# Where the last expert's down-projections stand in a two-layer attention and mixture-of-experts kernel

**Profiler page.** One profiled execution on the slowest core, in us unless ns is written; L12 is line 12 of the kernel. 1 busy time (PEld: TensorE's weight loads), 2 busy tenths in 40 slices (PEclk: granted clock), 3 DMA queues, 4 the chain that ended last, 5 costly groups with the idle time before them and its releaser, 6 DMA issues.

```text
span 2107.4 us, 31897 instructions
## 1 busy us (share of the span) xinstructions
PE 1917.6 (91%) x12224; PEld 1199.5 (57%) x12224; DVE 1281.6 (61%) x3097; ACT 1132.0 (54%) x2141; POOL 269.0 (13%) x401
## 2 busy tenths in 40 slices
PE   3978999989999899988999999998999989998687
PEld 1656666446664566636765466645666456663334
DVE  3862676457673685746765576745857368563633
ACT  1833654647536474375645566464753657436162
POOL 4021010030101301021010301003010120101001
PEclk7989999999999999999999999999999999999698
DMA  5707000043000610007000250004300070000000
GB/s 161 238 27 199 1 6 1 1 115 106 11 1 1 173 48 11 1 15 205 1 11 1 80 141 6 6 1 128 93 11 1 1 199 22 6 1 1 1 6 6
DMA packets 44769, 107.68 MB, mean 51 GB/s; under 512 B 6077, under 2 KB 7114, under 8 KB 44106
## 3 DMA queue, kind: packets, MB, share of 16 engines
q1 hardware_dynamic: 43946, 103.55, 17.2%
q0 software_dynamic: 672, 2.10, 0.3%
HBM read 61.59 MB, written 44.04 MB: 50 GB/s over the span
## 4 chain that ended last, share of the span: by engine, by line
PE 61%; DVE 13%; ACT 7%; issue 4%; DMA 4%; POOL 3%; SPq 1%; DVEq 0%; POOLq 0%; ACTq 0%
PE ps L694 15%; PE ps L686 13%; PE ps L513 5%; PE ps L522 5%; DMA rotated<-lo 4%; ACT pt L916 4%; PE ps L657 3%; PE ps L498 3%; PE ps L617 3%; PE ps L532 2%; DVE nm L1163 2%; PE ps L499 2%; DVE pb L1119 2%; PE ps L641 1%; DVE nm L1110 1%
## 5 line engine op out<-in xcount | busy, mean ns | idle before, releaser
L926 ACT ACTIVATE hid<-ps,f0b 128x512 f32<-128x512 f32 x288 | 196.1, 688 | 308.4 <-PE ps L686 288.9
L1163 DVE TENSOR_REDUCE nm<-ps 128x4 f32<-128x2048 f32 x128 | 293.1, 2290 | 74.9 <-PE ps L617 74.9
L876 ACT ACTIVATE pb<-ps,nm 128x128 f32<-128x128 f32 (+3 forms) x512 | 268.6, 532 | 121.1 <-DVE nm L1110 120.4
L694 PEld LDWEIGHTS ps<-f0w,hid 128*128 128x128 f32 x2304 | 270.4, 192 | 36.8 <-issue 33.5
L694 PE MATMUL ps<-f0w,hid 128*128 128x128 f32 x2304 | 285.8, 279 | 0.0
L1110 DVE TENSOR_REDUCE nm<-ps 128x1 f32<-128x128 f32 (+3 forms) x512 | 233.2, 485 | 65.7 <-PE ps L499 59.3
L916 ACT ACTIVATE pt<-ps 128x1024 f32<-128x1024 f32 x256 | 239.7, 1023 | 43.4 <-PE ps L645 43.4
L686 PE MATMUL ps<-xta,f0w 128*128 128x512 f32 x504 | 239.3, 606 | 2.2 <-ACT xta L853 2.2
L347 POOL TENSOR_SCALAR rstd<-mv 128x2 f32<-128x2 f32 x128 | 28.0, 219 | 1639.6 <-DVE mv L1052 1638.0
L498 PE MATMUL ps<-ks,qs 128*128 128x128 f32 (+3 forms) x512 | 204.4, 401 | 0.0
L1269 DVE SCALAR_TENSOR_TENSOR acc<-ps,comb,acc 128x128 f32<-128x128 f32 x416 | 116.9, 344 | 136.3 <-PE ps L694 136.1
(11 more groups left out here) (153 smaller groups left out, 2608.5 us busy)
## 6 DMA issues: line engine op xcount, KB each, us to landing
qs<-rotated SPq DMA_DIRECT2D x128, 256.0 KB, 4.9
rotated<-hi SPq DMA_DIRECT2D x40, 512.0 KB, 6.2
rotated<-lo SPq DMA_DIRECT2D x40, 512.0 KB, 7.0
ks<-rotated SPq DMA_DIRECT2D x64, 256.0 KB, 6.3
f0w<-f0w SPq DMA_DIRECT2D x2, 2304.0 KB
x<-x SPq DMA_DIRECT2D x8, 256.0 KB, 2.6
f1w<-f1w SPq DMA_DIRECT2D x2, 1024.0 KB
out<-x POOLq DMA_DIRECT2D x8, 256.0 KB, 2.4
```

Source lines behind the costliest of these rows:

```text
L694: last = pe.matmul(ps[:, y_bank(k, b, e), m * P:m * P + P], hid[e % 2][:, f, m * P:m * P + P], g["w2"][:, e, f, :], start=(f == 0), stop=( ...
L876: act.activation(pb[:, h % 2, SEG[i]:SEG[i] + n], ps[:, u % 4, 0:n], ACT.Exp, bias=nm[:, u % 8:u % 8 + 1], accum_out=sums[:, h % 2, i:i + ...
L926: act.activation(hid[e % 2][:, m, :], ps[:, 4 + u % RING, :], ACT.Gelu_apprx_tanh if k == "b" else ACT.Gelu, bias=g["b1"][:, e, m:m + 1]). ...
L1163: dve.tensor_reduce(nm1[:, i, :, hq], ps[:, 0:GROUPS, :], AX_X, ALU.max, negate=True).then_inc(c_nm, 1)
```

**Old kernel.**

- median of 3 runs: 2111.7 us (2109.43 to 2111.8)
- the profiled execution's own time: 2109.44 us
- its span: 2107.4 us
- PE (TensorE matmul) busy: 1917.6 us, 91%
- DVE (VectorE) busy: 1281.6 us, 61%
- ACT (ScalarE) busy: 1132.0 us, 54%
- POOL (GpSimd) busy: 269.0 us, 13%
- mean granted TensorE clock: 0.964
- chain of waits, share of the span: PE 61%, DVE 13%, ACT 7%, issue 4%, DMA 4%, POOL 3%

**Task.**

```python
x = x + _layernorm(_L0_attn_ref(_layernorm(x), Wq, Wk, Wv, Wo))      # "a": causal, 16 heads of 64, 4 kv heads, rope
x = x + _layernorm(_L0_ffn_ref(_layernorm(x), ...))                  # "b": 8 experts (top 2) + a shared one, 128-512-128
x = x + _layernorm(_L1_attn_ref(_layernorm(x), w_Q, w_K, w_V))       # "c": full, 16 heads of 8, no projection
x = x + _layernorm(_L1_ffn_ref(_layernorm(x), ...))                  # "d": router with a hidden layer, 4 experts (top 2)
# inside "b":
h = jax.nn.gelu(x @ w1.T + b1);  y = h @ w2.T + b2                   # one expert
acc = acc + we[:, None] * y                                          # we is 1 for the shared expert
```

**Patch.** For sequences 1 to 6 five down pieces of "b" are issued later: the last piece of expert 7 inside `c_main`, between two score products, and the four pieces of the shared expert in `phase_a`, between the two halves of the transposes for "d". The shared expert's output goes to PSUM bank 2 instead of 6. VectorE's addition of expert 7 follows the other experts' work without `b_out`; its addition of the shared expert follows the first `a_rotate`, and the output norm of "b" is cut in two, statistics after the first `a_low` and scaling after the second. GpSimd's part of the norm stands between two of its rotation steps. The third query pair's first projection (`a_first(a, 3)`) moves from before the transposes to after the router.

```diff
+def put_off(k, b):
+    return k == "b" and 1 <= b < NSEQ - 1
-def interleave(n):
+def interleave(k, b, n):
...
+    if put_off(k, b):
+        tail = tail[:NB - 1]
     return order + [("split", 0, 0)] + tail[:NB // 2] + [("turn", 0, 0)] + tail[NB // 2:]
...
         def y_bank(k, b, e):
+            if put_off(k, b):
+                return VBANK if e == n - 1 else YBANK
             return YLAST if e == n - 1 else YBANK
# GpSimd, phase_a; norm_scale("bo", i) leaves the loop over i
-                a_rope(a, 0, NG)
+                a_rope(a, 0, NG - 1)
+                if put_off("b", a - 1):
+                    norm_scale("bo", a - 1)
+                a_rope(a, NG - 1, NG)
# TensorE: to_channels is cut into to_channels_half(k, b, 0) and (k, b, 1)
# TensorE, a_first
                 if p == 3:
                     pe.wait_ge(a_v, 2 * b + 2)
+                    if put_off("b", b - 1):
+                        pe.wait_ge(f_acc["b"], (E0 + 1) * (b - 1) + E0 + 1)
# TensorE, c_main
                     if kb == 0 and hg == 0:
-                        pe.wait_ge(f_acc[k], FFN[k]["n"] * n + FFN[k]["n"])
+                        if not put_off(k, n):
+                            pe.wait_ge(f_acc[k], FFN[k]["n"] * n + FFN[k]["n"])
+                    if kb == 0 and hg == 1 and put_off(k, n):
+                        pe.wait_ge(f_acc[k], FFN[k]["n"] * n + FFN[k]["n"] - 1)
...
                         scores(2 * y)
+                        if y == 1 and put_off(k, n):
+                            piece(k, n, "down", E0 - 1, NB - 1)
                         scores(2 * y + 1)
# TensorE, phase_a
-                a_first(a, 3)
-                to_channels(k, n)
                 pieces = beside_attention(k, FFN[k]["n"])[0]
                 if k == "d":
+                    pe.wait_ge(a_v, 2 * a + 2)
+                    piece("b", a - 1, "down", E0, 0)
+                    piece("b", a - 1, "down", E0, 1)
+                    to_channels_half(k, n, 0)
+                    piece("b", a - 1, "down", E0, 2)
+                    to_channels_half(k, n, 1)
+                    piece("b", a - 1, "down", E0, 3)
                     d_router(n, a)
-                    a_second(a, 3)
+                    a_pair(a, 3)
# ScalarE, piece: the first hidden layer of "d" waits for the shared expert's down pieces
+                    if m == 0 and e == 0 and k == "d" and put_off("b", b + 1):
+                        act.wait_ge(f_y["b"], (E0 + 1) * (b + 1) + E0 + 1)
# VectorE, phase_a; b_out is cut into b_out_stats and b_out_scale
                 for p in range(NG):
                     a_rotate(a, p)
+                    if p == 0 and late:
+                        piece("b", a - 1, "down", E0, NB - 1)
                     if p == 2:
                         a_low(a, 0)
+                        if late:
+                            b_out_stats(a - 1)
                 routing_select(k, n)
                 a_low(a, 1)
+                if late:
+                    b_out_scale(a - 1)
                 routing_weights(k, n)
# VectorE, phase_b
-                b_out(b)
+                if put_off("b", b):
+                    piece("b", b, "down", E0 - 1, NB - 1)
+                else:
+                    b_out(b)
```

More of the change, by code:

```diff
@@ L415, in _ @@
                 c_residual(i - 1)
-                norm_scale("bo", i)
                 norm_scale("ai", i + 1)
@@ L440, in _, with to_channels_half @@
         def _(pe):
-            def to_channels(k, b):
[L443 to L447, removed]
+            def to_channels_half(k, b, h):
+                pe.wait_ge(xn_ready[k], 2 * b + h + 1)
+                for t in range(NB)[HALVES[h]]:
+                    last = pe.transpose(ps[:, xt_bank(k, b), t * P:t * P + P], xn[:, t, :], ident[:])
+                if h == 1:
+                    last.then_inc(xt_ps[k], 1)
+            def to_channels(k, b):
+                to_channels_half(k, b, 0)
+                to_channels_half(k, b, 1)
             def a_first(b, p):
@@ L754, in phase_a @@
                 else:
+                    a_first(a, 3)
+                    to_channels(k, n)
                     b_router(n)
@@ L771, in experts_and_attention @@
             def experts_and_attention(k, b, c, done, following):
-                for what, e, m in interleave(FFN[k]["n"])[done:]:
+                for what, e, m in interleave(k, b, FFN[k]["n"])[done:]:
                     if what == "stack":
@@ L984, in experts_and_attention @@
             def experts_and_attention(k, b, c):
-                for what, e, m in interleave(FFN[k]["n"]):
+                for what, e, m in interleave(k, b, FFN[k]["n"]):
                     if what == "turn":
@@ L1272, in piece, with b_out_stats, b_out_scale @@
                     last.then_inc(f_acc[k], 1)
-            def b_out(b):
+            def b_out_stats(b):
                 dve.wait_ge(f_acc["b"], (E0 + 1) * b + E0 + 1)
                 norm_stats("b", "bo", b, lambda t: acc[:, t, :])
+            def b_out_scale(b):
                 if not (isinstance(b, int) and b == 0):
@@ L1279, in b_out @@
                 norm_out_scale("b", b, lambda t: acc[:, t, :], acc, x1, x2)
+            def b_out(b):
+                b_out_stats(b)
+                b_out_scale(b)
             def rope(a):
@@ L1294, in phase_a @@
                 norm_in_scale(k, n)
+                late = put_off("b", a - 1)
                 for p in range(NG):
                     a_rotate(a, p)
+                    if p == 0 and late:
+                        piece("b", a - 1, "down", E0, NB - 1)
                     if p == 2:
                         a_low(a, 0)
+                        if late:
+                            b_out_stats(a - 1)
                 routing_select(k, n)
                 a_low(a, 1)
+                if late:
+                    b_out_scale(a - 1)
                 routing_weights(k, n)
```

**Effect.** Faster: a run takes 0.92% less time than it did.

| | before | changed |
|---|---|---|
| median | 2110.8 us (2109.4 to 2111.8) | 2091.2 us (2088.6 to 2094.1) |
| ratio | | 0.9908, 95% interval 0.9891 to 0.9925 |
| the profiled execution's own time | 2109.44 us | 2088.64 us |
| its span | 2107.4 us | 2086.6 us |
| PE busy | 1917.6 us, 91% | 1913.9 us, 92% |

The kernel became 19.7 us faster by the medians, about 3.3 us in each of six sequences.

A forecast was written before the change was run, and what follows sets the result against it. TensorE was taken to bound until the second attention, then ScalarE's exponentials, then the DRAM round trip. 4.47 - 0.7 = 3.8 us in each of six sequences, 22 us, a little taken off: 2091 us, range 2086 to 2103.

The forecast's parts named there:

- The front of the second attention: Before the second attention's exponentials: five of six down-projection pieces leave TensorE's queue, so they start 4.47 us earlier per sequence.
- The piece between the scores costs nothing: Between the second attention's scores: one piece returns where TensorE waits for ScalarE anyway, counted as nothing.
- The four pieces among the transposes: Last layer's transposes: 3.57 us of pieces fill 2.62 us idle; the 0.95 us left is soaked up by a 1.95 us wait.
- the round trip through DRAM: Before the first attention's first scores: rotated queries and keys through DRAM end last, not TensorE, which waits 1.95 us.
- The round trip starts 0.7 us later: Behind the second attention: four accumulations, 1.13 us, precede VectorE's second products; a shorter GpSimd wait leaves transfers about 0.7 us later.
- The norm mostly falls into waits: VectorE behind the first low part: the norm's statistics and scaling, some 4 us more, mostly fall into waits.
- The strongest way to the other side: Rope chain: 5 us of added VectorE work ahead of transfers delays the first attention 5 us, 2115 us; chance of slower 0.06.
- a little: Routing weights of the last layer: they come later, so an unspecified small amount is taken off the 22 us gain.

**Why the prediction was right.**

The forecast was 2091 us, and 2091.2 were measured. The parts of the sum, one by one:

**The front of the second attention.** The prediction said that ScalarE's exponentials wait for six down-projection pieces of 0.89 us, and that five of them, 4.47 us, would go. This is the main cause of the gain. The distance from ScalarE's copy of the maxima to the first exponential fell from 6.03 to 1.56 us in every one of the six sequences, 4.47 us. With only the last piece of expert 7 put back there, the distance became 2.45 us in all six and the kernel took 2096.6 us instead of 2092.2 on the same chip (the intervals of the two ratios just touch).

**The piece between the scores costs nothing.** It costs 0.12 us: the attention took 31.25 us with it and 31.13 without.

**The four pieces among the transposes.** The prediction had them fill 2.62 us of TensorE's idle time and the rest soaked up by a later wait. In the profiled step 0.75 us of that idle time was left, and the later wait of TensorE for the queries, 1.95 us before, was gone. With three quarters of these pieces left out the kernel was not faster (2095.2 us); in half of its sequences a lower granted clock gave the scores their time back, and in the other half the exponentials came no earlier at full clock.

The prediction was right that the round trip through DRAM ends last, but it named the wrong wait for it. In both kernels the first attention's exponentials follow ScalarE's copy of the last rotated pair, which waits until the third low part has landed (a wait of 6.70 us in the profiled step of the kernel before, 4.34 in that of the changed one), and not TensorE's first scores, which were about 2 us early in both. That slack, and not only the 1.95 us, is what soaked up TensorE's delay.

**The round trip starts 0.7 us later.** The first low part was stored 0.89 us later on the mean of six sequences (21.27 against 20.38 us after the attention's last copy). The step was slightly undersized, and it was put together of other parts: the additions delayed the third pair of products by 0.53 us; 0.27 came because VectorE's subtraction for that low part took 1.49 instead of 1.21 us, with GpSimd at work beside it; the rest is 0.3 us in two of the six sequences from before the additions. At the end of the stretch the delay was 0.70 us in one profile and 1.50 in another, since the transfers behind the first store take 1 us more in some sequences than in others. That VectorE's work ahead of this store is paid for is shown by the run that moved the norm's 1.46 us of statistics ahead of it and changed nothing else: the store came 1.57 us later, the kernel took 2101.9 us, 9.7 more than the changed kernel.

**The norm mostly falls into waits.** This holds for the scaling but not for the statistics. They stand on VectorE ahead of the second low part, and in the changed kernel its store is the one that waits for VectorE: it goes out 28.67 us after the copy instead of 27.36. The queue had reached this pair of stores at 27.64, and in the kernel before the low store followed 0.48 us behind that, so without waiting for VectorE it would have gone at about 28.1; by this estimate some 0.6 of the 1.31 us are due to what was added on VectorE ahead of the second low part, and the rest to the later first store. No run moved the statistics alone out of the way. TensorE's wait for VectorE's fourth pair of products grew from 0.69 to 1.89 us in the profiled step, and the routing weights are ready at 35.1 us instead of 32.5, neither on the path. The norm's statistics and scaling took 5.4 us and not "some 4", 2 of them because the scaling ran beside GpSimd.

**The strongest way to the other side** was that all of the added VectorE work lands ahead of the transfers. It did not: only the additions stand before the first store. The run with the statistics ahead shows what it would have begun to cost. Another way was not seen: with the norm in one block behind the second low part, and the additions cut to a quarter, both early stores and the query reads were as early as in the kernel before, and yet the kernel took 2099.6 us. TensorE waited 4.76 us for the routing weights in each of the six sequences and then ran at a mean granted clock of 0.65 to 0.85 up to the scores, so its scores came last.

The sum by the profile: 6 x (4.47 - 0.12 - 0.70) = 21.9 us. The last full period, with unchanged code, was 1.1 us longer in that profile. The medians differ by 19.7 us. The gain of 4.47 us is the firm part. That the median met the forecast within 0.2 us is luck: measured again, the delay of the exponentials was 1.50 us and not 0.70, which gives 6 x (4.47 - 0.12 - 1.50) = 17.1 us for that profile, and the prediction had the statistics cost nothing and took off "a little" for routing weights that were not on the path.

What stays open is how much of the 0.70 to 1.50 us the additions alone would give back. Cut to a quarter, they brought the store to 20.45 us and the kernel to 2087.0 us, ratio 0.9886 (0.9871 to 0.9901) against 0.9902 (0.9888 to 0.9917) for the changed kernel, and these intervals overlap.

**What to carry to other kernels.**

Before a stage that another engine bounds, TensorE's queue should hold only what that stage needs; each piece moved out of the way is worth its whole length, here 0.89 us, and inside or behind the stage it costs far less. In the stretch that receives the work, find the wait that ends last and put as little as possible ahead of the transfers that lead to it, not only ahead of the first: a queue that had set the pace can come to wait for the engine. Then look at the chain right behind it, because relieving the first can bring the second to the front. A wait of TensorE costs more than its length when the granted clock falls behind it; here 4.76 us of waiting, with the weights only 0.3 us later, made the scores 3 us late.

**What the runs showed of the hardware.**

VectorE and GpSimd can stand in each other's way in SBUF. In the changed kernel the late scaling runs beside GpSimd's rotation. The timeline of DVE and that of POOL there:

```profile
697.64 1.60 DVE L1115 TENSOR_SCALAR acc<-acc,mv,rstd 128x128 f32<-128x128 f32 x2
699.27 1.39 DVE L1118 TENSOR_TENSOR x<-x,acc 128x256 f32<-128x256 f32 x1
700.58 0.59 DVE L1115 TENSOR_SCALAR acc<-acc,mv,rstd 128x128 f32<-128x128 f32 x2
701.21 0.42 DVE L1118 TENSOR_TENSOR x<-x,acc 128x256 f32<-128x256 f32 x1
```

```profile
697.89 1.26 POOL L368 TENSOR_TENSOR oab<-prods 128x512 f32<-128x512 f32 x1 [2.89 <-DVE lo L1136]
699.11 1.27 POOL L369 TENSOR_TENSOR oab<-prods 128x512 f32<-128x512 f32 x1
700.33 3.11 POOL L390 TENSOR_TENSOR rt_ex<-euler,rt_lg 128x16 f32<-128x16 f32 x1
```

The first half of the scaling takes 1.60 and 1.39 us, the second half 0.59 and 0.42, as both halves took in the kernel before. The slow instructions end 0.1 to 0.3 us after GpSimd's, and GpSimd's own are not longer. It happened in all six sequences, 2 us in each, which is nearly all of the 12 us by which VectorE's busy time grew. It is hidden here, since VectorE waits 1.82 us for GpSimd right after. The same kind of overlap made the subtraction for the first low part 1.49 us instead of 1.21, and that one was on the path.

The Trainium skill, "SBUF — State Buffer", section "Who interferes with whom", says that a VectorE instruction with two SBUF inputs contends with a GpSimd instruction that reads SBUF, and that the loser is blocked for the whole instruction. The addition and the subtraction above have two SBUF inputs and agree with it: GpSimd's end plus their usual 0.42 and 1.21 us comes within 0.15 us of where they end. The scaling has one, which the page lets contend only in a two-port mode; no run here shows in which mode it ran.

The transfers scatter: with the same code, the stretch from the second attention's last copy to the first attention's exponentials took 49.7 to 51.3 us in one profile of the changed kernel and 50.2 to 52.2 in another, though the first store stood at 21.2 to 21.5 us in all of them.

TensorE's granted clock fell behind some of its waits for the routing weights. Over the eight profiles (48 sequences), the mean clock from the weights to the scores was below 1.00 behind each of the six waits of about 4.75 us (0.65 to 0.85), behind 8 of 26 waits of about 2.16 us (0.65 to 0.85), and behind none of the 16 sequences in which TensorE waited 2.0 us or less. What decides among the waits of 2.16 us, these runs do not show.
